# One-hot lists of tokens in 16 bit, split between VectorE and GpSimd

### Which function is being tuned?

```python
def _L0_ffn_ref(x, centroids, ln_g, ln_b, w1, b1, w2, b2):
    ...
    sort_by_expert = balanced_assignment(scores)        # 8 experts, 512 tokens each
    routed = feat[sort_by_expert].reshape(E, C, D)
    h = layer_norm(routed, ln_g, ln_b)
    h = jax.nn.gelu(jnp.einsum('ecd,edf->ecf', h, w1) + b1[:, None, :])
    h = jnp.einsum('ecf,efd->ecd', h, w2) + b2[:, None, :]
    out = routed + h
    inv = jnp.zeros((T,), dtype=jnp.int32).at[sort_by_expert].set(jnp.arange(T, dtype=jnp.int32))
    return out.reshape(T, D)[inv].reshape(x.shape)
...
def _L1_ffn_ref(inputs, rw1, rb1, rw2, rb2, W1, b1, W2, b2):
    ...
    score = jax.nn.relu(xf @ rw1 + rb1) @ rw2 + rb2
    _, topi = jax.lax.top_k(score, TOP_K)               # 2 of 8 experts for each token
    mask = jnp.zeros(score.shape, bool).at[jnp.arange(T)[:, None], topi].set(True)
    gate = jax.nn.softmax(jnp.where(mask, score, -jnp.inf), axis=-1)
    out = jnp.zeros_like(xf)
    for e in range(N_EXPERTS):
        h = jax.nn.relu(xf @ W1[e] + b1[e])
        y = h @ W2[e] + b2[e]
        out = out + gate[:, e:e + 1] * y
    return out.reshape(Bb, Ss, D)
```

### What does the change do?

Both lists now use float16 one-hots, VectorE makes only the row part, and GpSimd makes the column part. The first list's ring grows from 8 to 16 and its loop is unrolled; since float16 can't hold every token number, the near part of the number (1 to 2048) is summed, in two halves of the output columns, and two further VectorE steps add 2048 for tokens of the upper half. A copy of the iota in 16 bit is made ahead of the assignment. TensorE waits for both engines at each product, and GpSimd starts a list when VectorE signals that the slot numbers are written (`ids_ok`).

```diff
--- before.py
+++ after.py
@@ -248,8 +248,8 @@
         hid = sb("hid", [P, 2, FF, 512])
 
         routed = [R[:, 4 * e:4 * e + 4, :].rearrange("p t d -> p (t d)") for e in range(NE)]
-        slot_row_hot = x_rows[:].rearrange("p u (s n) -> p (u s) n", n=P)
-        slot_col_hot = xT[:, 0, 0:8 * NT].rearrange("p (k n) -> p k n", k=8)
+        slot_row_hot = x_rows[:].rearrange("p u n -> p (u n)").bitcast(F16).rearrange("p (k n) -> p k n", k=16)
+        slot_col_hot = xT[:, 0, 0:8 * NT].bitcast(F16).rearrange("p (k n) -> p k n", k=16)
 
         onehot = hid[0:32].rearrange("p u f n -> p (u f n)")[:, 0:SEQ + P]
         dist_bias = hid[:].rearrange("p u f n -> p (u f n)")[:, 2048:2048 + SEQ + P]
@@ -430,6 +430,8 @@
         rank_ps = sem("rank_ps")
         hot_ok = counter("hot_ok", "dve")
         hot_used = counter("hot_used", "pe")
+        ids_ok = sem("ids_ok")
+        column_hot_ok = sem("column_hot_ok")
         tokens_ok = sem("tokens_ok")
         block_in = [sem(f"block_in{k}") for k in range(4)]
         block_t = counter("block_t", "pe")
@@ -816,8 +818,10 @@
 
             for t in range(NT):
                 pe.wait_ge(slot_hot_ok, after(t))
-                nc.tensor.matmul(ps_fm[:, 0:NT], slot_row_hot[:, t % 8, :], slot_col_hot[:, t % 8, :], start=t == 0,
-                                 stop=t == NT - 1).then_inc(slot_hot_used, 1)
+                pe.wait_ge(column_hot_ok, t + 1)
+                half = NT * (t // 16)
+                nc.tensor.matmul(ps_fm[:, half:half + NT], slot_row_hot[:, t % 16, :], slot_col_hot[:, t % 16, :],
+                                 start=t % 16 == 0, stop=t % 16 == 15).then_inc(slot_hot_used, 1)
 
 
             inputs_in(pe, "rest")
@@ -962,6 +966,7 @@
 
             for i in range(2 * NT):
                 pe.wait_ge(hot_ok, after(i))
+                pe.wait_ge(column_hot_ok, NT + i + 1)
                 nc.tensor.matmul(ps_token[:, i // 16, :], row_hot[i // 8 % 2][:, i % 8, :], block_hot[i // 8 % 2][:, i % 8, :],
                                  start=i % 16 == 0, stop=i % 16 == 15).then_inc(hot_used, 1)
 
@@ -1442,6 +1447,7 @@
             inputs_in(dve, "moe")
             step(nc.vector.tensor_copy(digits16[:], digit_hot))
             step(nc.vector.tensor_copy(earlier16[:], earlier))
+            step(nc.vector.tensor_copy(iota16, iota))
             start = n_steps[0]
 
             def assign(e):
@@ -1536,15 +1542,17 @@
             for i, (x, y) in enumerate(((slot_row_i, row_f), (slot_col_i, col_f))):
                 step(nc.vector.tensor_scalar(x, slot_i, (P - 1, 7)[i], None, (ALU.bitwise_and, ALU.logical_shift_right)[i]))
                 step(nc.vector.tensor_copy(y, x))
-            with dve.Fori(0, NT // 8) as h:
-                for k in range(8):
-                    t = 8 * h + k
-                    dve.wait_ge(slot_hot_used, after(t - 8))
-                    nc.vector.tensor_scalar(slot_row_hot[:, k, :], iota, row_f.unsqueeze(2)[:, t, :], None, ALU.is_equal)
-                    nc.vector.tensor_scalar(slot_col_hot[:, k, :], iota[:, 0:NT], col_f.unsqueeze(2)[:, t, :],
-                                            choice_id.unsqueeze(2)[:, t, :], ALU.is_equal, ALU.mult).then_inc(slot_hot_ok, 1)
+            dve.sem_inc(ids_ok, 1)
+            for t in range(NT):
+                if t >= 16:
+                    dve.wait_ge(slot_hot_used, after(t - 16))
+                nc.vector.tensor_scalar(slot_row_hot[:, t % 16, :], iota16, row_f[:, t:t + 1], None,
+                                        ALU.is_equal).then_inc(slot_hot_ok, 1)
             dve.wait_ge(slot_hot_used, after(NT - 1))
-            nc.vector.tensor_scalar(routed_token[:], ps_fm[:, 0:NT], -1.0, None, ALU.add).then_inc(slots_ok, 1)
+            near_token, far_token = [ps_fm[:, NT * j:NT * (j + 1)] for j in range(2)]
+            step(nc.vector.tensor_scalar(row_f, far_token, 0.0, 16.0 * P, ALU.is_gt, ALU.mult))
+            step(nc.vector.tensor_tensor(row_f, row_f, far_token, ALU.add))
+            nc.vector.scalar_tensor_tensor(routed_token[:], near_token, -1.0, row_f, ALU.add, ALU.add).then_inc(slots_ok, 1)
 
             for e in range(NE):
                 dve.wait_ge(moe_y_ps, e + 1)
@@ -1702,13 +1710,13 @@
             begin(nc.vector.tensor_copy(slot_row, row_i))
             step(nc.vector.tensor_copy(slot_block, block_i))
             dve.wait_ge(route_ok, 3)
+            dve.sem_inc(ids_ok, 1)
             for i in range(2 * NT):
                 h, k = i // 8 % 2, i % 8
                 if i >= 16:
                     dve.wait_ge(hot_used, after(i - 16))
-                nc.vector.tensor_scalar(row_hot[h][:, k, :], iota16, slot_row[:, i:i + 1], None, ALU.is_equal)
-                nc.vector.tensor_scalar(block_hot[h][:, k, :], iota16[:, 0:BLOCKS], slot_block[:, i:i + 1],
-                                        near_id[:, i:i + 1], ALU.is_equal, ALU.mult).then_inc(hot_ok, 1)
+                nc.vector.tensor_scalar(row_hot[h][:, k, :], iota16, slot_row[:, i:i + 1], None,
+                                        ALU.is_equal).then_inc(hot_ok, 1)
 
             step(nc.vector.tensor_tensor(ended, block_ends.unsqueeze(1).to_broadcast([P, BLOCKS, NE]),
                                          iota[:, 0:BLOCKS].unsqueeze(2).to_broadcast([P, BLOCKS, NE]), ALU.is_le))
@@ -1862,6 +1870,12 @@
                         root(p + 2)
 
 
+            pool.wait_ge(ids_ok, 1)
+            for t in range(NT):
+                if t >= 16:
+                    pool.wait_ge(slot_hot_used, after(t - 16))
+                nc.gpsimd.tensor_scalar(slot_col_hot[:, t % 16, :], iota16[:, 0:NT], col_f[:, t:t + 1],
+                                        near_id[:, t:t + 1], ALU.is_equal, ALU.mult).then_inc(column_hot_ok, 1)
             pool.wait_ge(slots_ok, 2)
             pool.wait_ge(tokens_out, 16 * NG)
             pool.wait_ge(feat_added, NG)
@@ -1904,6 +1918,13 @@
                     ln_root(pool, 4, 2 * h + (LN_TOP + u), u)
 
 
+            pool.wait_ge(ids_ok, 2)
+            for i in range(2 * NT):
+                h, k = i // 8 % 2, i % 8
+                if i >= 16:
+                    pool.wait_ge(hot_used, after(i - 16))
+                nc.gpsimd.tensor_scalar(block_hot[h][:, k, :], iota16[:, 0:BLOCKS], slot_block[:, i:i + 1],
+                                        near_id[:, i:i + 1], ALU.is_equal, ALU.mult).then_inc(column_hot_ok, 1)
             pool.wait_ge(tokens_ok, 1)
             for u in range(2):
                 pool.wait_ge(y_out[u], 16 * NG // 2)
```

### What does the profiler show before the change?

How to read it: one execution, slowest core, us unless ns; L and a number is a source line. 1 busy time by engine, 2 the same in 40 slices (tenths; PEclk the granted TensorE clock), 3 DMA queues, 4 the chain that set the end, 5 groups by cost and what they waited for, 6 DMA issues and landing times.

```text
span 1207.0 us, 15887 instructions
## 1 busy us (share of the span) xinstructions
PE 721.1 (60%) x3957; PEld 484.4 (40%) x3957; DVE 812.6 (67%) x2391; ACT 523.9 (43%) x1149; POOL 634.3 (53%) x652
## 2 busy tenths in 40 slices
PE   2548888887667410000169936777668458888880
PEld 1123444444344300000156724555434237777770
DVE  2799898898853428888840057999945875544545
ACT  3346666666557500000004415777735115444444
POOL 1799999999965400000047632444421027777770
PEclk9789999999988555555559969999889659999995
DMA  3876564563320150000052130000011001111117
GB/s 100 209 158 141 124 154 108 132 141 78 70 79 18 42 132 0 0 0 0 0 155 64 46 85 1 1 1 1 1 35 36 1 12 48 50 48 50 50 48 217
DMA packets 68282, 79.52 MB, mean 66 GB/s; under 512 B 7520, under 2 KB 42720, under 8 KB 68224
## 3 DMA queue, kind: packets, MB, share of 16 engines
q1 hardware_dynamic: 61568, 65.21, 21.8%
q0 software_dynamic: 6656, 13.64, 3.5%
HBM read 31.71 MB, written 13.57 MB: 38 GB/s over the span
## 4 chain that ended last, share of the span: by engine, by line
POOL 29%; issue 21%; DVE 20%; PE 18%; ACT 5%; DMA 4%; SPq 1%; DVEq 1%; POOLq 0%; ACTq 0%
POOL x_rows L1912 5%; POOL top_d L1922 5%; DVE hid L1610 4%; POOL decays L1818 4%; POOL arena L1809 3%; POOL arena L1818 3%; POOL norm_rs L1797 3%; POOL R L1822 3%; PE ps L923 3%; PE ps L837 3%; PE ps L854 2%; PE ps L742 1%; PE ps L720 1%; PE ps L819 1%; PE ps L710 1%
## 5 line engine op out<-in xcount | busy, mean ns | idle before, releaser
L1871 POOL DMA_INDIRECT R<-tokens_d,routed_token x32 | 30.5, 953 | 208.2 <-DVE routed_token L1547 198.7
L1912 POOL DMA_INDIRECT x_rows<-y_d,decays x72 | 76.8, 1067 | 81.4 <-DVE decays L1724 59.7
L1118 ACT ACTIVATE xT<-ps,vectors 128x512 f32<-128x512 f32 x8 | 6.2, 771 | 205.3 <-PE ps L829 205.3
L804 PE MATMUL ps<-digits,count 128*128 128x16 f16 x56 | 11.0, 196 | 140.6 <-DVE xT L1476 140.6
L1330 DVE TENSOR_TENSOR_SCAN decay_rows<-ps,decay_rows,arena 128x512 f32<-128x512 f32 x64 | 81.3, 1271 | 15.9 <-POOL arena L1809 15.1
L1033 ACT ACTIVATE xn<-R,norm_nb,norm_rs 128x128 f32<-128x128 f32 x160 | 64.8, 481 | 59.3 <-POOL norm_nb L1801 58.9
L1896 POOL TENSOR_TENSOR hid<-hid 128x512 f32<-128x512 f32 (+3 forms) x48 | 47.9, 997 | 78.0 <-DVE hid L1610 52.0
L1610 DVE RECIPROCAL hid<-hid 128x512 f32<-128x512 f32 (+3 forms) x32 | 83.1, 2619 | 7.5 <-ACT hid L1168 7.2
L1330 DVE TENSOR_TENSOR_SCAN decay_rows<-ps,arena 128x512 f32<-128x512 f32 x64 | 77.4, 1209 | 13.5 <-POOL arena L1809 13.4
L1922 POOL DMA_INDIRECT top_d<-x_rows,decays x72 | 71.2, 989 | 29.2 <-issue 20.1
L1218 ACT ACTIVATE hid<-ps,k_slots 128x128 f32<-128x128 f32 x288 | 81.7, 373 | 2.7 <-PE ps L981 2.7
(11 more groups left out here) (265 smaller groups left out, 2040.2 us busy)
## 6 DMA issues: line engine op xcount, KB each, us to landing
moe_w<-v_sb SPq DMA_DIRECT2D x128, 256.0 KB, 4.9
X<-in_L_attn_x_dram SPq DMA_DIRECT2D x4, 512.0 KB, 6.2
moe_w<-in_L_ffn_w_dram SPq DMA_DIRECT2D x8, 256.0 KB, 5.1
moe_w<-in_L_ffn_w_dram SPq DMA_DIRECT2D x1, 2048.0 KB, 10.6
tokens_d<-xn SPq DMA_DIRECT2D x8, 256.0 KB, 2.3
decay_rows<-in_L_ffn_W_dram SPq DMA_DIRECT2D x1, 2048.0 KB, 10.2
R<-moe_d SPq DMA_DIRECT2D x4, 512.0 KB, 6.1
y_d<-xn SPq DMA_DIRECT2D x8, 256.0 KB, 2.3
```

The costliest lines, as they stand in the source:

```text
L1912: nc.gpsimd.indirect_dma_start(out=block_x[:, b % 4, :], out_offset=None, in_=y_d, in_offset=bass.IndirectOffsetOnAxis(ap=token_of[:, b:b ...
```

### How fast was the old version?

| what | value |
|---|---|
| time, median of 3 runs | 1208.64 us (1206.74 to 1210.93) |
| the profiled execution: time, span | 1208.75 us, 1207.0 us |
| busy share of the span | PE 60%, VectorE (DVE) 67%, ScalarE (ACT) 43%, GpSimd (POOL) 53% |
| mean granted clock of TensorE | 0.829 |
| GpSimd idle ahead of the first gathers (L1871) | 208.2 us, of it 198.7 us ended by the write of `routed_token` (L1547) |
| GpSimd idle ahead of the second gathers (L1912) | 81.4 us, of it 59.7 us ended by the write of `token_of` (L1724) |

### What happened to the run time?

The kernel now needs 1.1% more time.

The kernel after takes 1222.70 us (median of 4 runs, 1220.32 to 1224.16) against 1208.81 us before: a ratio of 1.0114, 95% interval 1.0095 to 1.0134, so it is 13.9 us slower. The profiled execution took 1220.32 us with a span of 1218.5 us.

The account below looks back on a forecast made before the run. The prediction took VectorE to bound both lists before and GpSimd's column parts after. List 1 at minus 5.9 us and list 2 at minus 3.4 us gave minus 9.3 us, from 1208.81 to 1199.5 us, range 1188 to 1214.

Parts of the forecast that it names:

- both lists lie on the path to the end: Both lists: GpSimd's gathers wait for routed_token and token_of and little else runs meanwhile; lists take 14.8 and 25.6 us before.
- GpSimd's column parts would set the pace: Both lists: VectorE's row parts need only 5.4 and 10.9 us, GpSimd's column parts 8.2 and 21.8 us.
- the steps which work out the expert of each block would be hidden in GpSimd's time: Between list 2 and its result: expert steps add nothing to the predicted 22.2 us.
- the price of GpSimd's operation: Column part on GpSimd, in no row, estimated from two-input operations: 255 ns for 32 columns, 340 ns for 72.
- the predicted 8.9 us: List 1 after the change: 8.2 us of column parts, 0.3 us last product, 0.4 us two VectorE steps; minus 5.9 us.
- 22.2 us: List 2 after the change: 21.8 us of column parts and 0.4 us for the last product; minus 3.4 us.
- minus 9.3 us: Both lists together: list 1 minus 5.9 us and list 2 minus 3.4 us.
- The rival that the prediction named: Both lists: engines take turns, list 1 14.3 us, list 2 33 us, kernel near 1215.5 us; chance about one in five.

### Why was the prediction wrong?

**The main cause.** The column parts that moved cost GpSimd more than VectorE had needed for both parts. GpSimd needs 0.46 us for a column part of 32 columns and 0.58 us for one of 72, while VectorE, which had made both parts before, needed 0.43 us and 0.37 us for a whole step, all from start to start. Work taken from the busier engine went to one that takes longer for half of the step than VectorE for all of it. In the second list 64 x 0.58 us = 37 us replaced 64 x 0.37 us = 24 us. From its last step ahead to its first reading that list grew from 25.8 to 39.0 us and the first list from 15.3 to 16.1 us, 14.0 us together, and the kernel from 1208.8 to 1222.7 us. With both parts back on VectorE in 16 bit it took 1207.5 us.

**What held.** The prediction said that both lists lie on the path to the end: the time grew by 13.9 us, the lists by 14.0 us. It said that GpSimd's column parts would set the pace: GpSimd is busy for 38.18 of 39.00 us, and VectorE waits 7.96 us at the end. It said that the steps which work out the expert of each block would be hidden in GpSimd's time: they ran from 981.25, ten microseconds ahead of the end of the list, though the first of them held up one operation of GpSimd by about 0.6 us.

**The step that failed** is the price of GpSimd's operation. It was interpolated between GpSimd's products of two tensors (204 ns at 8 columns, 457 ns at 128), 255 ns for 32 columns and 340 ns for 72, and an operation with one input tensor was taken as a sign that the true price was lower still. The interpolation itself was good for that operation: the product of two tensors, run by itself at those sizes, took 253 and 337 ns. But the column part is another operation, a comparison and a multiplication with a scalar for each partition, and by itself, with VectorE at rest, it took 497 and 599 ns. From start to start that is 0.45 and 0.59 us, about twice the 0.21 and 0.29 us of the product. Why this form is so dear on GpSimd stays open. With the predicted price replaced by the spacing of the trace, list 1 comes to 32 x 0.455 + 0.7 = 15.3 us in place of the predicted 8.9 us (16.1 us measured: 0.35 us until GpSimd begins, 14.93 us for its 32 operations, whose first eight ran about 0.5 us apart beside VectorE, and 0.8 us behind them), and list 2 to 64 x 0.58 + 0.4 = 37.5 us in place of 22.2 us (39.0 us measured, of which 38.2 us are GpSimd's 64 operations). Against the 14.8 and 25.6 us that the prediction had read for the lists before, its sum turns from minus 9.3 us to plus 12.4 us with this one price changed; the lists measured plus 14.0 us.

The Trainium skill (GPSIMD Engine Reference, "Elementwise — side-by-side cycle accounting") gives about 2.6 cycles an element for `tensor_tensor`, an operation on two tensors; with the 1.2 GHz of the same section that makes an estimate of some 2.2 ns. The runs agree, with (337 - 253) / 40 = 2.1 ns a column. The Trainium skill (GPSIMD Engine Reference, "Engine selection") calls an operation with one input roughly line-rate on GpSimd. Here the measurement decides otherwise for this form. In duration a column costs (599 - 497) / 40 = 2.6 ns, more than in the product, and at 32 columns the operation takes 497 - 253 = 244 ns longer than the product. For 72 columns it holds GpSimd for 0.58 us, where it held VectorE for 0.21 us in the kernel before.

**The rival that the prediction named**, the two engines taking turns, gave the right direction for another reason: its 1215.5 us rested on the cheap operation, with 0.17 + 0.34 = 0.51 us for a step of list 2. But the expensive operation keeps its 0.58 us when VectorE rests, and while both work, VectorE makes 21 row parts in 4.03 us and GpSimd eight column parts in 5.11 us. Working side by side on the list costs GpSimd a tenth there (0.64 against 0.58 us). The Trainium skill (SBUF — State Buffer, "Who interferes with whom") says that one engine blocks the other for a whole instruction where VectorE is in a two-port mode; 21 VectorE instructions beside eight of GpSimd in those microseconds do not show that here, and whether VectorE ran in that mode isn't in the trace. A hold-up of about a whole instruction does show once in each list 2 that both engines share: one column part took 1.19 us instead of 0.60 while VectorE compared two float32 tensors in 0.77 us. In the kernel with every second part it took 1.40 instead of 0.64 us, and in the one with the multiplication on VectorE 0.95 instead of 0.46 us, beside the same comparison. In the kernel after it accounts for 0.6 of the 13.9 us. That the comparison held the operation up is read from the three traces; no run took the comparison away.

**How far the cause carries.** Give GpSimd only every second column part, and in the second list each engine has work of about the same length for two steps: 0.62 us for GpSimd's one operation, 0.61 us for VectorE's three. The lists then took 10.3 and 21.8 us and the kernel 1202.0 us, against 1208.5 us of the kernel before in the same series, 0.55% less (ratio 0.9945, 0.9928 to 0.9962). Taking the second scalar and its multiplication off GpSimd brought its spacing to 0.34 and 0.43 us and the kernel to 1211.2 us in one run. In the latter GpSimd still set the pace, and the time followed its price; with every second part, VectorE ended both lists.

### What carries over to other kernels?

Price a move by the same kind of operation on the engine that receives it; a neighbour with the same number of columns can be off by a factor of two, and here that turned the sign of the sum. Compare the new engine's time for its part with the old engine's time for all of the step: where the part alone is longer, the whole part must not move, and a share of it is sized so that both engines finish together. Distances between starts give what a step costs; the last steps of a list, with the other engine at rest, tell an engine's own price from what the two engines cost each other.

### What was not expected of the hardware?

- On GpSimd a comparison and multiplication with a scalar for each partition costs 599 ns for 128 x 72 and 497 ns for 128 x 32, against 337 and 253 ns for a product of two tensors of the same size, and 16 bit data is no cheaper than float32 (4.71 and 4.69 us for eight).
- The parts of that price at 72 columns, by groups of eight: the second scalar and its multiplication cost 4.71 - 3.49 = 1.22 us for eight, and constants in place of two scalars save 4.71 - 4.21 = 0.50 us.
- VectorE in 16 bit and GpSimd slowed each other by only about a tenth on one list: GpSimd's operation of 72 columns went from 0.58 to 0.62 and 0.64 us, and three VectorE instructions of the first list from 0.525 to 0.57 us.
- Beside one VectorE comparison of two float32 tensors (128 x 576, 0.74 to 0.77 us) a GpSimd operation took 0.5 to 0.8 us longer than its neighbours, in all three kernels where the two met.
